# A graph layer's matrix product: the last 147 row tiles turned by DMA and VectorE in place of TensorE, with other chunks of columns and another order ahead of the loop

## The diff under test

From tile 244 on TensorE does not transpose z. SyncE starts four transfers within SBUF for each tile (`deal_out`): the piece q of 192 columns of all 128 rows goes to the 32 partitions 32q to 32q+31 of `pieces_t`, so that partition 32q+j holds the piece of rows 4j to 4j+3. VectorE then turns this tile in 32 by 32 blocks with one instruction (`turn` in the vector block), which writes the turned z into the same PSUM tile that TensorE wrote. z of these tiles is made one step earlier (tile t+2 in step t, in place of t+1).

For the blocks to fall in place, a chunk of the contraction is now every sixth column of z and not 128 columns in a row, for all tiles: W is loaded with rows 6p to 6p+5 in partition p, and TensorE's transposes of tiles 0 to 243 read columns c, c+6, c+12 and so on. The scans run 10 windows ahead, the edge gathers 13, and in a step GpSimd gathers the sums before it gathers the edges. Ahead of the loop W's low part is taken in six subtractions of 768 columns, put between the first scans, and the first z is made before the last two of the first eight scans. Buffers that only the branch for unsorted edges uses now lie in `pieces_t`; those lines are left out of the diff.

```diff
--- before.py
+++ after.py
@@ -22,8 +22,11 @@
 UNROLL = 6
 LEAD = 6
 FIRST_READS = (5, 6)
-SCAN_AHEAD = 8
-GATHER_AHEAD = 11
+SCAN_AHEAD = 10
+GATHER_AHEAD = 13
+BLOCK = 32
+SWITCH = 244
+TURNED = ()
 WINDOWS = 256
 FAR = 1 << 17
 
@@ -76,6 +79,8 @@
     HALF = D // 2
     WIDE = 512
     REST = D - WIDE
+    PARTS = P // BLOCK
+    PIECE = D // PARTS
     TILES = -(-NODES // P)
     FULL = NODES - (P - 1) * TILES
     EVEN = (P - 1) // 16 * 16
...
@@ -271,6 +276,24 @@
                 return FIRST_READS[t.first]
             return WINDOWS if t.off + LEAD - 1 >= WINDOWS else t.first + LEAD
 
+        def by_blocks(t):
+
+            return t.exists(TILES) and (not t.below(SWITCH) or t.off % UNROLL in TURNED)
+
+        def pieces_slot(t):
+
+            if t.below(SWITCH):
+                n = sum(k % UNROLL in TURNED for k in range(t.off))
+                return n % 2, t.i * (len(TURNED) // 2) + n // 2
+            n = sum(k % UNROLL in TURNED for k in range(SWITCH)) + t.off - SWITCH
+            return n % 2, t.i * (UNROLL // 2) + n // 2
+
+        def scanned(t):
+
+            if t.first < 2:
+                return [Tile(0, SCAN_AHEAD - 2 + 2 * t.first + k) for k in range(2)]
+            return [t + SCAN_AHEAD] if (t + SCAN_AHEAD).exists(WINDOWS) else []
+
         read = []
         loop_of = {first + k: Tile(0, first + k % UNROLL, count, first) for first, count in POOL_LOOPS
                    for k in range(count * UNROLL)}
@@ -308,7 +331,7 @@
             sp.dma_start(edge_list[EDGES:EDGES + WINDOWS, :].rearrange("(p k) e -> p (k e)", p=P), far_edge[:, :]
                          ).then_inc(list_out, 16)
             sp.wait_ge(consts, 3)
-            sp.dma_start(w_raw[:, :, :], w.rearrange("(c p) n -> p c n", p=P)).then_inc(w_in, 16)
+            sp.dma_start(w_raw[:, :, :], w.rearrange("(p c) n -> p c n", p=P)).then_inc(w_in, 16)
             sp.dma_start(bias[:, :], b.partition_broadcast(P)).then_inc(b_in, 16)
             for k in range(HR):
                 sp.dma_start(h_t[:, k, :], zeros[:, :]).then_inc(ring_zeroed, 16)
@@ -327,15 +350,25 @@
                 with sp.Fori(0, TCOLS + 1) as r:
                     sp.dma_start(node_sums[bass.ds(r * P, P), :], zeros[:, :]).then_inc(sums_zeroed, 16)
 
+            def deal_out(t):
+
+                k, _ = pieces_slot(t)
+                sp.wait_ge(z_ready, t.n + 1)
+                for q in range(PARTS):
+                    sp.dma_start(pieces_t[q * BLOCK:(q + 1) * BLOCK, k, :].rearrange("j (s c) -> j s c", s=PARTS),
+                                 z_t[:, t.slot(2), q * PIECE:(q + 1) * PIECE]).then_inc(pieces_in[k], 16)
+
             def step(t):
-                if (t + SCAN_AHEAD).exists(WINDOWS):
-                    store_sums(t + SCAN_AHEAD)
+                if by_blocks(t + 2):
+                    deal_out(t + 2)
                 if (t + 4 - XR).exists(TILES) and (t + 4).exists(TILES):
                     load_x(t + 4)
-
-            for k in range(SCAN_AHEAD):
+                for j in scanned(t):
+                    store_sums(j)
+
+            for k in range(SCAN_AHEAD - 2):
                 store_sums(Tile(0, k))
-            steps(sp, step, TILES - 5)
+            steps(sp, step, TILES - 3)
 
 
         @block.gpsimd
@@ -448,19 +481,21 @@
             taken = pool.value_load(general[0:1, 0:1], min_val=0, max_val=1)
 
             def gather_all(taken):
-                for k in range(HR, SCAN_AHEAD):
-                    gather_edges(Tile(0, k))
+                gather_edges(Tile(0, 6))
+                gather_edges(Tile(0, 7))
                 pool.wait_ge(sum_index_ready, 1)
                 pool.sem_inc(paced, 1)
-                for k in range(GATHER_AHEAD - SCAN_AHEAD):
+                for k in range(3):
                     gather_sums(Tile(0, k), taken)
-                    gather_edges(Tile(0, SCAN_AHEAD + k))
+                    gather_edges(Tile(0, 8 + 2 * k))
+                    if 9 + 2 * k < GATHER_AHEAD:
+                        gather_edges(Tile(0, 9 + 2 * k))
 
                 def step(t):
+                    if (t + 3).exists(TILES):
+                        gather_sums(t + 3, taken)
                     if (t + GATHER_AHEAD).exists(WINDOWS):
                         gather_edges(t + GATHER_AHEAD)
-                    if (t + 3).exists(TILES):
-                        gather_sums(t + 3, taken)
 
                 steps(pool, step, TILES - 4, POOL_LOOPS)
 
@@ -534,8 +569,8 @@
             def step(t):
                 if t.exists(TILES):
                     z_high(t)
-                if (t + SCAN_AHEAD).exists(WINDOWS):
-                    scale_rows(t + SCAN_AHEAD)
+                for j in scanned(t):
+                    scale_rows(j)
                 if (t - 4).exists(TILES):
                     normalise(t - 4)
                 if (t - 3).exists(TILES):
@@ -731,10 +766,6 @@
                 dve.wait_ge(at_ready, 1)
             dve.tensor_tensor(sum_index[:, :], missing[:, :], sum_at[:, :], ALU.add).then_inc(sum_index_ready, 1)
 
-            dve.reciprocal(inverse[:, :], degree[:, :]).then_inc(inverse_ready, 1)
-            dve.wait_ge(w_hi_ready, 1)
-            dve.tensor_tensor(w_lo, w_raw[:, :, :], w_hi.bitcast(F32), ALU.subtract).then_inc(w_split, 1)
-
             def scan(j):
                 k = j.slot(AR)
                 dve.wait_ge(scaled_ready, j.n + 1)
@@ -751,6 +782,14 @@
                 dve.scalar_tensor_tensor(out=z_t[:, t.slot(2), :], in0=g_t[:, t.slot(GR), :],
                                          scalar=sum_scale[:, bass.ds(t.n, 1)], in1=x_t[:, t.slot(XR), :],
                                          op0=ALU.mult, op1=ALU.add).then_inc(z_ready, 1)
+
+            def turn(t):
+
+                k, use = pieces_slot(t)
+                dve.wait_ge(pieces_in[k], 16 * PARTS * (use + 1))
+                at_least(dve, zl_ready, (t - 2).n + 1)
+                dve.transpose(z_flat[t.slot(2)].rearrange("p (c j s) -> p s c j", c=KC, s=PARTS),
+                              pieces_t[:, k, :].rearrange("p (s j c) -> p s c j", s=PARTS, c=KC)).then_inc(zt_ready, 1)
 
             def z_low(t):
                 k = t.slot(2)
@@ -794,20 +833,42 @@
                     finish(t - 4)
                 if t.exists(TILES):
                     z_low(t)
-                if (t + 1).exists(TILES):
+                if (t + 1).exists(TILES) and not by_blocks(t + 1):
                     make_z(t + 1)
+                if by_blocks(t + 2):
+                    make_z(t + 2)
+                if by_blocks(t + 1):
+                    turn(t + 1)
                 if (t - 2).exists(TILES):
                     add_up(t - 2)
-                if (t + SCAN_AHEAD).exists(WINDOWS):
-                    scan(t + SCAN_AHEAD)
+                for j in scanned(t):
+                    scan(j)
                 if (t - 2).exists(TILES):
                     mean(t - 2)
 
+            def split_w(c):
+                dve.tensor_tensor(w_lo[:, c, :], w_raw[:, c, :], w_hi[:, c, :].bitcast(F32), ALU.subtract
+                                  ).then_inc(w_split, 1)
+
+            scan(Tile(0, 0))
+            scan(Tile(0, 1))
+            dve.wait_ge(w_hi_ready, 1)
+            split_w(0)
+            scan(Tile(0, 2))
+            split_w(1)
+            scan(Tile(0, 3))
+            scan(Tile(0, 4))
+            for c in range(2, KC - 1):
+                split_w(c)
+            scan(Tile(0, 5))
+            split_w(KC - 1)
+            dve.reciprocal(inverse[:, :], degree[:, :]).then_inc(inverse_ready, 1)
+            make_z(Tile(0, 0))
+            scan(Tile(0, 6))
+            scan(Tile(0, 7))
+            dve.wait_ge(inverse_ready, 1)
             dve.wait_ge(b_in, 16)
-            for k in range(SCAN_AHEAD):
-                scan(Tile(0, k))
-            dve.wait_ge(inverse_ready, 1)
-            make_z(Tile(0, 0))
+            dve.wait_ge(w_split, KC)
             steps(dve, step, TILES + 3)
 
 
@@ -841,19 +902,20 @@
             with pe.If(taken > 0):
                 with pe.Fori(0, EC) as c:
                     pe.wait_ge(c_spread, c + 1)
-                    nc.tensor.transpose(o_ps[1][:, 0, 0:EP], c_spread_t[:, :], ident[0:EP, 0:EP]).then_inc(c_turned, 1)
+                    nc.tensor.transpose(o_ps[1][:, 0, 0:EP], c_spread_t, ident[0:EP, 0:EP]).then_inc(c_turned, 1)
                     pe.wait_ge(c_scaled, c + 1)
                     for h in range(2):
-                        ins = nc.tensor.matmul(o_ps[0][0:EP, h, 0:HALF], c_same_t[:, :],
+                        ins = nc.tensor.matmul(o_ps[0][0:EP, h, 0:HALF], c_same_t,
                                                c_rows_t[:, h * HALF:(h + 1) * HALF], start=True, stop=True)
                     ins.then_inc(c_summed, 1)
 
             def turn(t):
                 pe.wait_ge(z_ready, t.n + 1)
                 at_least(pe, zl_ready, (t - 2).n + 1)
+                if t.off > 0 and by_blocks(t - 1):
+                    pe.wait_ge(zt_ready, t.n)
```

(21 more changed lines are left out.)

## The computation

```python
deg = segment_sum(ones, dst_with_loops, num_segments=n)
norm = rsqrt(deg)[src_with_loops] * rsqrt(deg)[dst_with_loops]
h = x @ W
out = segment_sum(h[src_with_loops] * norm[:, None], dst_with_loops, num_segments=n) + b
y = x + out
return (y - mean(y)) / sqrt(var(y) + 1e-5)      # over the 768 columns
```

## Baseline

| | before |
|---|---|
| time, median of three runs | 2849.47 us |
| profiled execution: time, span | 2846.5 us, 2844.7 us |
| TensorE busy | 2784.6 us (98%) |
| VectorE busy | 2114.2 us (74%) |
| ScalarE busy | 1427.8 us (50%) |
| GpSimd busy | 1093.0 us (38%) |
| mean granted clock of TensorE | 0.991 |
| chain that ended last | TensorE 97% |
| HBM read, written | 411.76 MB, 254.67 MB |

### Profiler output for the unedited kernel

The page is one execution under the profiler, slowest core; times in us unless marked ns, Lnnn a source line. Parts: engine busy times, 40 slices in busy tenths (PEclk is TensorE's granted clock), DMA queues, the critical chain, the costliest instruction groups (busy, mean ns, idle before and its releaser), DMA issues.

```text
span 2844.7 us, 50489 instructions
## 1 busy us (share of the span) xinstructions
PE 2784.6 (98%) x14286; PEld 2319.6 (82%) x14286; DVE 2114.2 (74%) x4032; ACT 1427.8 (50%) x2418; POOL 1093.0 (38%) x1197
## 2 busy tenths in 40 slices
PE   7599999999999999999999999999999999999998
PEld 2488888888888888888888888888888888888887
DVE  8677777777777787777777777766666666666665
ACT  9355555555555555555555555544444444444444
POOL 4655545555555555455545555311111111111110
PEclk9799999999999999999999999999999999999999
DMA  5577777777777777777666666644444444444443
GB/s 173 164 244 253 247 247 246 250 249 247 249 251 246 249 246 246 248 247 236 225 207 194 191 193 193 190 134 138 139 132 133 137 138 136 134 132 135 135 135 98
DMA packets 213903, 553.81 MB, mean 195 GB/s; under 512 B 49692, under 2 KB 49945, under 8 KB 213842
## 3 DMA queue, kind: packets, MB, share of 16 engines
q1 hardware_dynamic: 96786, 261.60, 27.9%
q0 software_dynamic: 60096, 138.08, 17.7%
q10 hardware_dynamic: 56976, 153.63, 14.4%
HBM read 411.76 MB, written 254.67 MB: 234 GB/s over the span
## 4 chain that ended last, share of the span: by engine, by line
PE 97%; DVE 1%; DMA 1%; issue 1%; POOL 0%; ACT 0%; DVEq 0%; ACTq 0%; POOLq 0%
PE o_ps L866 39%; PE o_ps L871 19%; PE o_ps L868 19%; PE o_ps L872 10%; PE z_ps L855 9%; PE z_ps L824 1%; DMA chunk_sb<-in_edges_dram,chunk_at 0%; DMA window_sums<-a_t 0%; DVE w_parts L736 0%; DMA g_t<-window_sums,sum_ring 0%; DVE a_t L743 0%; DVE hot_tile L587 0%; DVE guess L658 0%; POOL lim L353 0%; ACT yo_t L525 0%
## 5 line engine op out<-in xcount | busy, mean ns | idle before, releaser
L866 PE MATMUL o_ps<-w_parts,zh_t 128*128 128x512 f32 x4692 | 1511.8, 403 | 0.1
L508 ACT CAST zh_t<-z_ps 128x768 fp32r<-128x768 f32 x391 | 312.9, 800 | 1363.7 <-PE z_ps L855 1363.7
L866 PEld LDWEIGHTS o_ps<-w_parts,zh_t 128*128 128x128 f32 x4692 | 852.9, 188 | 171.9 <-issue 0.3
L868 PE MATMUL o_ps<-w_parts,zh_t 128*128 128x512 f32 x2346 | 922.5, 393 | 0.0
L411 POOL DMA_INDIRECT g_t<-window_sums,sum_ring x391 | 421.2, 1077 | 1209.1 <-DMA window_sums<-a_t 612.0
L758 DVE TENSOR_TENSOR zl_t<-z_ps,zh_t 128x768 fp32r<-128x768 f32 x391 | 374.3, 957 | 633.5 <-ACT zh_t L508 633.5
L871 PE MATMUL o_ps<-w_parts,zl_t 128*128 128x512 f32 x2346 | 842.2, 395 | 0.0
L872 PE MATMUL o_ps<-w_parts,zl_t 128*128 128x256 f32 x2346 | 657.1, 280 | 0.0
L868 PEld LDWEIGHTS o_ps<-w_parts,zh_t 128*128 128x128 f32 x2346 | 440.5, 188 | 114.2
L871 PEld LDWEIGHTS o_ps<-w_parts,zl_t 128*128 128x128 f32 x2346 | 440.1, 188 | 106.0
L872 PEld LDWEIGHTS o_ps<-w_parts,zl_t 128*128 128x128 f32 x2346 | 441.8, 188 | 17.5
(11 more groups left out here) (101 smaller groups left out, 886.7 us busy)
## 6 DMA issues: line engine op xcount, KB each, us to landing
x_t<-in_x_dram SPq DMA_DIRECT2D x343, 384.0 KB
out_dram<-yo_t ACTq DMA_DIRECT2D x343, 384.0 KB
window_sums<-a_t SPq DMA_DIRECT2D x256, 384.0 KB, 3.2
x_t<-in_x_dram SPq DMA_DIRECT2D x48, 336.0 KB
out_dram<-yo_t ACTq DMA_DIRECT2D x48, 336.0 KB
g_t<-window_sums,sum_ring POOLq DMA_INDIRECT x391
h_t<-in_x_dram,source_ring POOLq DMA_INDIRECT x256
h_w<-source_weight,source_ring POOLq DMA_INDIRECT x256
```

What stands on the lines that cost most here:

```text
L866: nc.tensor.matmul(wide, zh_t[:, k, c, :], part[:, c, 0:WIDE], start=(c == 0 and part is w_hi), stop=False)
L868: nc.tensor.matmul(both, zh_t[:, k, c, :], w_parts[:, c, :, WIDE:D], start=(c == 0), stop=False)
```

## On the chip

The edit saved 1.7% of the run time.

The kernel after takes 2800.22 us (median of four runs, 2798.09 to 2803.1), the kernel before 2848.89 us beside it: a ratio of 0.9834, 95% interval 0.9822 to 0.9845. It is faster by 49 us or 1.7%, half of the forecast 96 us. The time lies inside the range of 2736 to 2840 us that was given, on the slow side of the forecast 2753 us.

The account below looks back on a forecast made before the run. The prediction took TensorE to bound the kernel, busy 500.00 of 500 us; 2849 - 101 (transposes gone) + 10 (bubbles and late pieces) - 5 (ahead of the loop) = 2753 us, range 2736 to 2840.

Parts of the forecast that it names:

- a chance of 0.06: For the whole kernel's time, the chances given were faster 0.75, same 0.06, slower 0.19.
- TensorE bounds the kernel, and six transposes of 0.69 us leave 147 late tiles: Tiles 244 to 390: TensorE, always busy, loses six transposes on the path, 147 x 0.69 = 101 us; period 6.28 us.
- The early tiles cost nothing new: Tiles 0 to 243, still turned by TensorE reading every sixth column: the sum had no term for them.
- the strongest way to slower: Tiles 0 to 243: reads 24 bytes apart double the 0.69 us, adding 168 us, to 2921 us; slower overall had 0.19.
- VectorE's turn takes 0.9 to 1.4 us: Late tiles: one strided turn on top of VectorE's 4.6 us a tile makes 5.6 to 6.0, fitting into 6.28 us.
- The pieces have a whole period to land, off the path: Late tiles: the dealt-out pieces have a whole period to land, off the path that sets the end.
- 10 us for late pieces and the switch together: An allowance of 10 us in the sum for bubbles at the switch and for late pieces.
- weaker way to slower: Last tiles: a VectorE turn over 1.7 us, or crowded DMA, holds them at 6.97 us: about 2845 us.
- DMA bandwidth is enough: Late tiles: dealing out adds at most about 2.6 us to 2.9 of DMA work, 5.5 of 6.28 us.
- Ahead of the loop 5 us are won: Before the loop: splitting the 4.90 us subtraction of W's low part and gathering sums first starts tile one 5 us earlier.

## Review

### Why the prediction was wrong

The forecast was 2753 us, 96 us faster; measured were 2800 us, 49 us faster, inside the range but half the gain. At 1.7% the gain is also under the 2% from which a kernel counts as faster here, and the forecast gave so small a change a chance of 0.06. The gain itself comes from the six transposes that TensorE no longer makes for 147 tiles, worth 97 us. The main cause of the shortfall is the read of every sixth column, 24 bytes apart: it slowed TensorE's own transposes of tiles 0 to 243, a cost of 33 us that the sum didn't have. With only those reads made dense again the kernel took 2767.4 us. With both 24-byte reads dense, TensorE's and VectorE's, it took 2746.7 us, within 7 us of the forecast.

- **TensorE bounds the kernel, and six transposes of 0.69 us leave 147 late tiles.** Right. Late tiles would go from 6.96 to 6.30 us, which was reached (TensorE busy 500 of 500 us) when VectorE's turn read densely; the estimate of 6.28 us was within 0.02 us. What the transposes held was 0.66 us, measured from their first load to the next load for the product. They are worth 147 x 0.66 = 97 us, against the 101 us forecast.
- **The early tiles cost nothing new.** This step failed, and it is the larger miss. The chunks of every sixth column belong to the new way of turning, but W has one order for all tiles, so the 244 tiles that TensorE still turns pay for it too. The forecast had named this, as the strongest way to slower, at a doubling of the 0.69 us (168 us), and had put it at nothing in the sum. The cost was neither: 33 us. A tile went from 6.97 to 7.10 us, 0.133 us; the other chunks alone, put into the kernel before, made it slower by 55 us (2901.96 against 2847.06 us), and 391 x 0.133 is 52 us. The load of z into TensorE went from a mean of 140 to 231 ns, the six of them, which overlap, from 0.66 to 0.78 us.
- **VectorE's turn takes 0.9 to 1.4 us.** This step failed too. It took 1.62 us. With dense reads and writes it took 0.99 us; with a dense write alone it stayed at 1.62 us, so the read 24 bytes apart is enough to cause it. What the strided write would cost beside a dense read was not run. A turn of this length alone holds nothing up: with the pieces early and the turn at 1.61 us, TensorE stayed full. The Trainium skill, in Advanced Engine Details and Errata, section SBUF Cachelines, says that an SBUF line has 16 bytes and that at least two hits on it are needed to hide the access; a step of 24 bytes never hits a line twice. The traces of both engines agree in direction (0.99 to 1.62 us, 140 to 231 ns); they don't show the line itself.
- **The pieces have a whole period to land, off the path.** This step failed in the late tiles; the sum allowed 10 us for late pieces and the switch together, and the late tiles lost 16. From z done to the last piece landed went 6.3 us in the tile looked at, as long as the period: some 2 us for SyncE to issue four transfers one after another (0.55 to 0.78 us each), and 4.3 us from the last one's issue to its landing. z, dealing out, turn and the rest of VectorE's work form a round that spans two tiles: 6.3 us to the last piece, 1.6 us for the turn and 4.7 us to the end of the next z in the same buffer are 12.6 us, just twice TensorE's 6.30, with no slack left. So VectorE waited now and then (in 13 of 78 tiles, 6.4 us in all), its next sum left PSUM late and TensorE waited: 6.41 in place of 6.30 us a tile, 147 x 0.11 = 16 us. Three cuts at this round each gave about that much back: a turn of 0.99 us (2782.0 us), 0.7 us less bias work (2785.8 us), and one transfer in place of four with the turn still at 1.61 us (2785.0 us). The last one shows that VectorE was not simply full: it was busy 483 of 500 us there and TensorE 500. In the first two the pieces landed no earlier (median 3.4 us from the issue, as in the kernel after), so late pieces alone don't hold TensorE either; it takes both. With one transfer the landing also fell, to 2.5 us. How much of the delay is SyncE's issuing and how much the transfers' own time was not taken apart. The forecast's weaker way to slower, a turn of over 1.7 us or crowded transfers that hold the late tiles at 6.97 us, named the right place, but the tiles came to 6.41 us.
- **DMA bandwidth is enough.** Right: the share rose from 0.41 to 0.70, and at 0.76, with the turn at 0.99 us, it held nothing.
- **Ahead of the loop 5 us are won.** Only 2 were. The first z came 5.6 us earlier (95.97 in place of 101.57 us), but z of the next two tiles waited 3.9 and 2.8 us for gathered sums, and by tile 2 only 2 us were left.

In one sum: 2849 + 33 (early reads) - 97 (turns gone) + 16 (late round) - 2 = 2799 us.

### What to carry to other kernels

When an engine is relieved by a layout that another engine needs, price that layout on every instruction that reads it, also in the part of the kernel that keeps the old way: here 0.133 us over 244 tiles took a third of the 97 us won. A transfer that is off the path by bandwidth can be on it by latency: add up producer, issues, landing and consumer around the whole loop and hold the sum against the buffers' periods (here two tiles). An engine that is 95% busy beside a late transfer should be tested by shortening the transfer alone, since cutting the engine's work frees the round as well and can't tell the two apart.

### What the runs showed of the hardware

- VectorE's 32 by 32 turn of 128x768 float32 from SBUF to PSUM takes 0.99 us with dense operands, about as much as its other operations on 768 columns (0.96 to 1.01 us), and 1.62 us when the read steps by 24 bytes; with that read, a dense write to PSUM in place of one that steps by 16 bytes doesn't change the time, and a strided write beside a dense read was not run. The Trainium skill, in the Vector Engine (DVE) Microarchitecture Reference, section 3.8, has the turn sustain one element per cycle per lane, with which the dense turn agrees in that it costs no more than the others.
- TensorE's float32 loads of 128x128 that step by 24 bytes cost 0.133 us for the six transposes of a tile: from load to load the six take 0.78 us in place of 0.66, far less than twice.
- Four transfers of 96 KB within SBUF took SyncE 0.55 to 0.78 us each to issue, and each landed 2.4 to 4.9 us after its issue (median 3.4):

```profile
L358 SPq DMA_DIRECT2D pieces_t<-z_t x312: 552/604/780, 1903.8 to 2399.8; - x156
...
DMA to landing us min/median/max: 2.4/3.4/4.9
```

The first line has minimum, median and maximum of the issues in ns, for the stretch 1900 to 2400 us.
